# Attention products with the values joined: two tiles of keys in one run of sixteen instructions

**Profiler page.** One profiled execution on the slowest core, in us unless ns is written; L12 is line 12 of the kernel. 1 busy time (PEld: TensorE's weight loads), 2 busy tenths in 40 slices (PEclk: granted clock), 3 DMA queues, 4 the chain that ended last, 5 costly groups with the idle time before them and its releaser, 6 DMA issues.

```text
span 872.5 us, 15489 instructions
## 1 busy us (share of the span) xinstructions
PE 791.9 (91%) x4955; PEld 237.3 (27%) x4957; DVE 714.3 (82%) x924; ACT 616.9 (71%) x1181; POOL 146.0 (17%) x163
## 2 busy tenths in 40 slices
PE   7489999899999999999988999989998999889976
PEld 4012222222322223322322223332232223222323
DVE  7689998898898888898978988889888988988212
ACT  3027878778777877778766887768876787778861
POOL 3000200420020401511020500702020200201021
PEclk9579999999999999999999999999999999999998
DMA  3750000082230000064212000026222000000000
GB/s 114 177 120 2 2 2 14 1 185 43 39 88 3 2 2 2 27 126 102 39 55 39 2 2 3 26 58 134 39 51 52 1 2 3 26 2 2 2 25 12
DMA packets 26130, 35.45 MB, mean 41 GB/s; under 512 B 5376, under 2 KB 14336, under 8 KB 26048
## 3 DMA queue, kind: packets, MB, share of 16 engines
q1 hardware_dynamic: 26048, 34.42, 17.6%
HBM read 18.94 MB, written 15.47 MB: 39 GB/s over the span
## 4 chain that ended last, share of the span: by engine, by line
PE 65%; DVE 18%; ACT 6%; issue 5%; DMA 4%; SPq 1%; POOL 0%; POOLq 0%; ACTq 0%; DVEq 0%
PE pv_bank L449 24%; PE score_bank L418 22%; DVE neg_max L767 12%; PE row_bank L435 7%; ACT probs L638 6%; PE row_bank L545 4%; PE score_bank L538 3%; DMA stacked_max<-max_row 2%; DMA q_op<-stacked_max 1%; PE score_bank L468 1%; PE row_bank L496 1%; DVE max_parts L730 1%; PE score_bank L480 1%; DVE max_parts L728 1%; DVE stats L675 1%
## 5 line engine op out<-in xcount | busy, mean ns | idle before, releaser
L767 DVE TENSOR_REDUCE neg_max<-row_bank 128x1 f32<-128x1024 f32 x512 | 613.2, 1221 | 98.6 <-PE row_bank L435 93.5
L638 ACT ACTIVATE probs<-score_bank 128x512 f32<-128x512 f32 x1024 | 550.7, 599 | 169.6 <-PE score_bank L418 167.1
L435 PE MATMUL row_bank<-k_op,q_op 51*128 51x512 bf16 x1024 | 328.6, 392 | 40.1 <-DVE neg_max L767 27.1
L418 PE MATMUL score_bank<-q_op,k_op 54*128 54x512 bf16 x1024 | 327.9, 383 | 26.2 <-ACT probs L638 14.6
L449 PE MATMUL pv_bank<-probs,v_cur 128*32 128x512 f32 x2048 | 273.6, 606 | 0.7 <-ACT probs L638 0.7
L418 PEld LDWEIGHTS score_bank<-q_op,k_op 54*128 54x128 bf16 x1024 | 74.3, 93 | 343.0 <-ACT probs L638 307.0
L435 PEld LDWEIGHTS row_bank<-k_op,q_op 51*128 51x128 bf16 x1024 | 70.3, 94 | 103.4 <-DVE neg_max L767 87.5
L804 POOL TENSOR_SCALAR rstd<-mean_var 128x4 f32<-128x4 f32 x16 | 3.7, 232 | 432.6 <-DVE mean_var L683 328.9
L449 PEld LDWEIGHTS pv_bank<-probs,v_cur 128*32 128x32 f32 x2048 | 40.3, 108 | 81.8 <-issue 59.7
L545 PE MATMUL row_bank<-wt,hid 128*128 128x128 f32 x256 | 36.2, 286 | 1.2 <-ACT hid L628 0.8
L538 PE MATMUL score_bank<-x1T,wt 128*128 128x512 f32 x64 | 35.2, 639 | 0.0
(11 more groups left out here) (96 smaller groups left out, 391.3 us busy)
## 6 DMA issues: line engine op xcount, KB each, us to landing
q_op<-stacked_q SPq DMA_DIRECT2D x32, 192.0 KB
k_op<-stacked_k SPq DMA_DIRECT2D x32, 192.0 KB
stacked_q<-q_parts SPq DMA_DIRECT2D x16, 192.0 KB, 2.8
stacked_k<-k_parts SPq DMA_DIRECT2D x16, 192.0 KB, 3.0
xT<-x_t SPq DMA_DIRECT2D x4, 512.0 KB, 4.5
stacked_q<-q_parts SPq DMA_DIRECT2D x16, 128.0 KB, 3.0
stacked_k<-k_parts SPq DMA_DIRECT2D x16, 128.0 KB, 3.1
resid_in<-x SPq DMA_DIRECT2D x8, 256.0 KB, 2.7
```

The source lines that it names most:

```text
L418: nc.tensor.matmul(bank[:], k_op[rows, 2 * g + pair, c * P:(c + 1) * P], q_op[rows, 2 * g + pair, qh * HALF:(qh + 1) * HALF], start=True, ...
L435: mm = nc.tensor.matmul(half_of(bank, kh), q_op[r:r + KB, 2 * g + pair, q0:q0 + P], half_of(k_op[r:r + KB, 2 * g + pair], kh), start=True, ...
L638: nc.scalar.activation(probs[:, c % PROBS_RING, hh, :], bank[:], ACT.Exp).then_inc(S["score_read"], 1)
L767: nc.vector.tensor_reduce(neg_max[:, unit % 2, hh, t:t + 1], bank[:], AX_X, ALU.max, negate=True).then_inc(S["row_read"], 1)
```

**Old kernel.**

| what | before |
|---|---|
| median of 3 runs | 878.76 us (876.85 to 879.35) |
| profiled execution | 874.57 us, span 872.5 us |
| mean granted TensorE clock | 0.976 of full speed |
| TensorE matmul | 791.9 us busy (91%), 4955 instructions |
| VectorE | 714.3 us busy (82%), 924 |
| ScalarE | 616.9 us busy (71%), 1181 |
| row maxima, L767, VectorE | 613.2 us busy, x512 |
| exponentials, L638, ScalarE | 550.7 us busy, x1024 |
| products with the values, L449, TensorE | 273.6 us busy, x2048 |
| chain that ended last | PE 65%, DVE 18%, ACT 6%, issue 5%, DMA 4% |

**Computes.**

```python
q, k, v = split(x @ Wq.T + bq), split(x @ Wk.T + bk), split(x @ Wv.T + bv)
q_stp = q @ Wqs.T + bqs
cross_kv = jnp.cross(k @ Wks.T + bks, v @ Wvs.T + bvs, axis=-1)
scores = (einsum('bhqd,bhkd->bhqk', q, k) + einsum('bhqc,bhkc->bhqk', q_stp, cross_kv)) * temp
attn = softmax(scores, axis=-1)
out = einsum('bhqk,bhkd->bhqd', attn, v)
...
x = layernorm(x + out @ Wo.T + bo)
x = layernorm(x + relu(x @ W1 + b1) @ W2 + b2)
```

**Patch.** The products of tiles c-2 and c-1 both stand in the second step of tile c where c is even, sixteen instructions in a row, and no products stand where c is odd. The closing step of the last batch has two tiles as well. A step's `pv` is now a list; waits that count finished products follow the new order of counting. Sizes, banks, buffers and everything else in the steps stay.

```diff
@@ -155,8 +133,8 @@
 
 
 
-    def __init__(self, exp=None, heads=(), maxima=(), pv=None, finished=None, jobs=()):
-        self.exp, self.heads, self.maxima, self.pv = exp, heads, list(maxima), pv
+    def __init__(self, exp=None, heads=(), maxima=(), pv=(), finished=None, jobs=()):
+        self.exp, self.heads, self.maxima, self.pv = exp, heads, list(maxima), list(pv)
         self.finished, self.jobs = finished, list(jobs)
 
 
@@ -206,10 +184,10 @@
                 maxima = [tile for tile in maxima if tile[0] < UNITS]
             c, part = divmod(s, 2)
             any_before = tail_before or (u, c) != (0, 0)
-            pv = divmod(u * TILES + c - 1, TILES) if part and any_before else None
+            pv = [divmod(u * TILES + c - n, TILES) for n in (2, 1)] if part and c % 2 == 0 and any_before else []
             steps.append(Step((u, c), HEAD_PAIRS[part], maxima, pv, u - 1 if pv and c == 0 else None, jobs))
     if not project_next:
-        steps.append(Step(pv=(UNITS - 1, TILES - 1), finished=UNITS - 1))
+        steps.append(Step(pv=[(UNITS - 1, TILES - 2), (UNITS - 1, TILES - 1)], finished=UNITS - 1))
     return steps
 
 
@@ -240,8 +218,8 @@
                 self._count("score", ("exp", step.exp, hh))
             for tile in step.maxima:
                 self._count("row", ("max", tile))
-            if step.pv:
-                self._count("pv", step.pv)
+            for tile in step.pv:
+                self._count("pv", tile)
             if step.finished is not None:
                 self._count("saved", step.finished)
             for job in step.jobs:
@@ -260,7 +238,7 @@
 
         if ("pv", divmod(n, TILES)) in self.number:
             return self.after("pv", divmod(n, TILES))
-        return self.base["pv"] - (-2 - n) if ("pv", (-1, TILES - 1)) in self.number else 0
+        return self.base["pv"] - (-3 - n) if ("pv", (-1, TILES - 1)) in self.number else 0
 
 
 def build(nc, x, x_t, w, out):
@@ -556,13 +534,15 @@
                             wait(pe, shift_loaded[u % 2], seg.after(f"shift{u % 2}", key))
                         for hh in step.heads:
                             if hh == LAST_HEAD and not step.maxima and step.pv:
-                                values(*step.pv)
+                                for tile in step.pv:
+                                    values(*tile)
                             scores(u, c, hh)
                             next(rows, None)
                     for _ in rows:
                         pass
-                    if step.pv and (step.maxima or not step.exp):
-                        values(*step.pv)
+                    if step.maxima or not step.exp:
+                        for tile in step.pv:
+                            values(*tile)
                     for kind, i in step.jobs:
                         job(kind, i)
 
@@ -639,7 +619,7 @@
                                                  ACT.Exp).then_inc(S["score_read"], 1)
                     if step.finished is not None:
 
-                        wait(act, S["pv_done"], seg.after("pv", step.pv))
+                        wait(act, S["pv_done"], seg.after("pv", step.pv[-1]))
                         qh, g = divmod(step.finished % UNITS, GROUPS)
                         nc.scalar.activation(attn[:, qh, g, :], pv_bank[:], ACT.Identity).then_inc(S["attn_saved"], 1)
                     for kind, i in step.jobs:
```

**Effect.** Change in run time: +11.6%.

The changed kernel took 980.5 us (975.47 to 982.07), the kernel before 878.51 us (876.85 to 879.35): ratio 1.116, 95% interval 1.112 to 1.121. The change costs 102 us. In the profiled executions the span grew from 872.5 to 973.3 us.

What follows compares the result with a forecast made beforehand. VectorE was taken to set the pace without jobs, TensorE to have no gap with them. Join savings against bank waits summed to a loss of about 4 to 5 us a batch, 18 us in all: 897 us, range 876 to 915.

Steps and rivals of the forecast that it cites:

- the direction: Whole kernel: the change makes it slower, chance 0.75, against 0.17 for faster and 0.08 for same.
- The pace without jobs: Tiles without other jobs: VectorE sets the pace at 2.40 us a tile and would idle about 0.85 us in two tiles.
- The saving of a join: TensorE at joined runs: two hold 1.86 us, a join saves 0.24 us; about 128 joins on saturated TensorE give 31 us.
- The pairs with jobs: Pairs outside the about 12 losing most: close scores, bank stalls and starved ScalarE, between 0.2 us gain and 0.4 us loss.
- the sum: All pairs of tiles together: a loss of about 4 to 5 us a batch, 18 us in all.
- 12 pairs of a batch: By where jobs stand, about 12 of a batch's 32 pairs of tiles lose 0.4 to 0.85 us each.
- The strongest way to the other side: Stages with jobs, bound by TensorE alone, keep 0.2 us of each join and outweigh stretches without jobs: about 868 us.

**Why the prediction was wrong: the direction held, the loss was several times larger.**

The time is 102 us longer (980.5 against 878.5 us), not 18. The main cause is that TensorE fills no bank in a run of 1.9 us, and then, in the tile without products, makes four scores and four row halves that must wait for two row banks and three score banks; with these waits came the lower clock. With the products of both tiles still in every second tile, but as two runs of eight in its two steps, the kernel took 906.6 us, 31 us more than the kernel before beside it: about 71 us of the loss come with the join into one run, about 31 us with the placement. Of the 102 us an estimated 33 to 43 are the lower clock.

**The pace without jobs: right in kind, a little too dark.** The prediction said that VectorE sets the pace there, that the two row banks just hide 1.0 us in which TensorE fills none, and that a pair of tiles would lose 0.85 us. It lost 0.69 us (4.79 to 5.48 us), and VectorE stood idle 1.17 us after the run.

**The saving of a join: right.** Predicted were 0.24 us for each. Two runs held TensorE for 2.00 us, the joined one for 1.86 us, and one entry of 0.31 us became a step of 0.22 us from score to score: 0.23 us in all. In kernels whose row maxima and exponentials take half of their elements the intervals around the products shrink by 38 us net of the scores that take their place, 0.30 us for each of 128 joins.

**The pairs with jobs: the term that was mis-sized.** They were put between a gain of 0.2 and a loss of 0.4 us, and in the sum at about nothing. The sum was too small even for its own terms: 12 pairs of a batch at 0.4 to 0.85 us and 20 at -0.2 to 0.4 us come to 38 us in all at their middle and 73 us at their top, where 18 us and a range up to 36 us were named. The pairs with jobs are most of the kernel, and at full clock a typical one lost 0.4 to 0.9 us: a feed-forward pair 0.60 us (6.26 to 6.86), a norm pair 0.86 us (7.39 to 8.25). All pairs at full clock lost 0.47 us on average, which over 127 is about 60 us, where the sum had 18 us in all. The error was to take the absence of a gap on TensorE as a sign of slack in the banks. The run of products stood where a wait for a bank would have been, and taken away from a tile it leaves the wait. In the feed-forward pair three fills of score banks in that tile start 0.84 us late in all, where the join saves 0.24 us. One of the three waits, 0.24 us for a bank that ScalarE's feed-forward operation reads, is the same with two runs of eight, and so is the pair (6.84 us). In the norm pair the waits are for row banks that VectorE holds, 0.83 and 1.01 us, and with two runs of eight the pair is back at 7.39 us. Even with half the elements in row maxima and exponentials the changed kernel was 27 us slower (841.0 against 813.6 us); about 6 us of this are longer waits for the transfer that puts the row maxima beside the queries, and the feed-forward pair still took 6.51 against 6.25 us with the same wait of 0.24 us.

The Trainium skill, "Perfetto Trace Analysis", section "Optimization Strategy", takes a gap that keeps coming back on the engine that should be saturated as a possible sign of too little SBUF or PSUM for the next tile; the 0.24 us in the tile without products of the feed-forward pair, released by ScalarE and seen at 14 places of the changed kernel, agree with it. Whether more banks would take them away no run here tests.

**The clock: left out.** The prediction had no term for it, since the kernel before had almost no time at the lower level between opening and closing (about 3 us). The changed kernel has about 96 us there, at 1.2 GHz, 92.9 us of them between the first and the last run of products. The same steps took 9.41 us with 6.0 us at the lower level and 6.61 us at full clock, 0.46 us for each us. Another pair of cycles, 8.90 against 6.88 us, gives 0.38 us, and executions of the changed kernel, 981.4 against 973.3 us with 23 us more at the lower level, give 0.36 us. So I estimate the clock at 33 to 43 of the 102 us. Ahead of one dip TensorE had been busy 5.97 of 8.25 us, waiting for row banks; but the same steps of another batch, busy 6.01 of 8.24 us, had no dip behind them, so that share alone doesn't tell a dip. With only the row maxima taken over half of the keys, 24 us at the lower level were left and the loss was 53 us; with three products of zeros put into the waits the clock rose from 0.931 to 0.962, though these products cost more than they gave (993.8 us).

The Trainium skill, "TensorE: Matmul & The Clock Gate", section "Terms", puts the penalty at the throttled time times the share of clock that is missing. By that an estimate for the 92.9 us at half of the clock is 46 us; the 0.36 to 0.46 us measured here for each us give 33 to 43 us, so the trace agrees at its upper figure and lies below at its lower one.

**The strongest way to the other side** was that the stages with jobs are bound by TensorE alone and keep 0.2 us of each join. It did not come about: a few pairs at full clock lost nothing (5.83 to 5.80 us), and none of them kept 0.2 us.

What stays open: the loss isn't split with certainty between row banks and score banks. With whole row maxima it was 102 us, with halved ones 53, with halved exponentials as well 27, but these parts are not independent. The 0.36 to 0.46 us for a us at the lower clock rest on two pairs of cycles and on differences from execution to execution; no kernel here held the clock without other cost. With two runs of eight the products of one tile also stand a step earlier, so that the join and this shift aren't told apart. Why a dip comes in one pass of the same steps and not in another isn't shown.

**What to carry to other kernels.**

Independent work of one engine between two stretches that share a few banks is the place where the banks come round. Before joining such work into longer runs, count for each consumer how long its filled banks last against the new run, and for the producer how many fills now stand in a row against the turn of a bank; an entry saved is worth little beside that. Don't read a matmul engine without gaps as banks with slack: look at how late the next fill would start if the run weren't there. Where the join makes the matmul engine wait, add the clock as a term of its own, even if the kernel before shows full speed throughout.

**What the runs showed of the hardware.**

The clock fell in a kernel whose TensorE was still busy 86% of the span. The longest wait of TensorE for a bank behind the opening was 1.2 us. One dip lay behind a cycle in which TensorE was busy 5.97 of 8.25 us, another behind one in which it was busy 5.14 of 5.81 us, and none behind one with 6.01 of 8.24 us; the same steps of one loop ran at full clock in one pass and at 0.68 in another. A us at the lower clock cost 0.36 to 0.46 us. A run of sixteen products took 1.92 us, and 3.57 us at the lower level in one of the norm cycles. A run of sixteen products in four column groups held TensorE 1.86 us until the next score, two runs of eight 2.00 us.
